# A ring for gathered rows with 144 places in place of 128 (graph network, two layers)

## What was changed

`RING`, the number of places in the ring, goes from 8 bodies to 9, that is from 128 items to 144. The constants behind it follow: `RG`, groups in the ring, 32 to 36; `RB`, bodies in the ring, 8 to 9; `TURNS`, full turns of the ring, 6 to 5; `REST`, items behind the last full turn, 64 to 112. Buffers laid out behind the ring in SBUF move up by 2048 columns. The count that VectorE gives at L837, `RG - EARLY // G`, goes from 24 to 28.

```diff
-RING = 8 * BODY
+RING = 9 * BODY
 RG = RING // G
 RB = RG // STEPS
 TURNS = NI // RING
 REST = NI % RING
```

## What the kernel has to compute

```python
w = mlp2(edge_attr_8) + mlp2(edge_attr_16)                       # per edge, 64 values
alpha = ((x @ Wq)[dst] * w * (x @ Wk)[src]).reshape(E, 8, 8).sum(-1) / sqrt(8) * edge_weight[:, None]
out = segment_sum(alpha[..., None] * (x @ Wv)[src].reshape(E, 8, 8), dst) / 32
x = layernorm(x + out)
x = layernorm(x + attention(attention(x, src, dst), src, dst))
```

## Baseline

| | |
|---|---|
| time, median of 3 runs | 2746.9 us (2744.93 to 2747.68) |
| profiled execution: its own time | 2749.66 us |
| profiled execution: span | 2747.8 us |
| busy share of the span: TensorE, VectorE, ScalarE, GpSimd | 70%, 68%, 53%, 61% |
| mean granted TensorE clock | 0.758 of full speed |
| fetches into the ring (L487): count, busy, mean | 832, 863.6 us, 1038 ns |
| idle time of GpSimd ahead of them, and most of it until | 609.0 us; L887 of VectorE's queue, 342.2 us |
| first and last fetch start | 96.6 us, 1547.8 us |

### One profiled run, no edit

The page is one execution under the profiler, slowest core; times in us unless marked ns, Lnnn a source line. Parts: engine busy times, 40 slices in busy tenths (PEclk is TensorE's granted clock), DMA queues, the critical chain, the costliest instruction groups (busy, mean ns, idle before and its releaser), DMA issues. The chain is left out here.

```text
span 2747.8 us, 47863 instructions
## 1 busy us (share of the span) xinstructions
PE 1934.0 (70%) x11350; PEld 1052.7 (38%) x11352; DVE 1858.8 (68%) x4115; ACT 1458.4 (53%) x2545; POOL 1689.0 (61%) x1309
## 2 busy tenths in 40 slices
PE   5466666667999999999988536666667365666665
PEld 3233333335666666666666421111111111111122
DVE  4544444435777777777766668888886688888874
ACT  1133333334445444444434218787878277777784
POOL 7588400004777777777777418777778177777774
PEclk7555555558999999999977658887778778877777
DMA  2255444443333333333333521112222202222000
GB/s 57 79 209 207 188 168 168 171 177 107 95 92 94 93 92 93 93 93 93 93 89 88 178 116 43 52 74 84 84 84 84 84 1 84 84 84 84 0 0 12
DMA packets 95716, 265.82 MB, mean 97 GB/s; under 512 B 35823, under 2 KB 59791, under 8 KB 87167
## 3 DMA queue, kind: packets, MB, share of 16 engines
q1 hardware_dynamic: 67486, 206.99, 20.2%
q0 software_dynamic: 28128, 57.66, 8.1%
HBM read 176.68 MB, written 87.86 MB: 96 GB/s over the span
## 5 line engine op out<-in xcount | busy, mean ns | idle before, releaser
L487 POOL DMA_INDIRECT edge_mem<-table,edge_mem x832 | 863.6, 1038 | 609.0 <-DVEq L887 342.2
L528 POOL TENSOR_TENSOR node_mem<-node_mem 128x896 f32<-128x896 f32 x350 | 727.0, 2089 | 197.1 <-ACT node_mem L614 141.2
L623 ACT ACTIVATE ps<-node_mem 128x448 f32<-128x448 f32 x700 | 435.8, 623 | 166.2 <-POOL node_mem L528 92.0
L1028 DVE SCALAR_TENSOR_TENSOR node_mem<-ps,edge_mem 128x448 f32<-128x448 f32 x700 | 407.9, 616 | 164.9 <-ACT ps L623 107.4
L614 ACT ACTIVATE node_mem<-node_mem 128x448 f32<-128x448 f32 x700 | 457.8, 655 | 0.0
L1298 PE MATMUL ps<-node_mem 128*64 128x448 f32 x700 | 296.5, 724 | 170.1 <-DVE node_mem L1028 130.7
L1003 DVE SCALAR_TENSOR_TENSOR ps<-edge_mem,node_mem,ps 128x448 f32<-128x448 f32 x672 | 415.2, 679 | 0.0
L1298 PE MATMUL ps<-node_mem,x 128*64 128x448 f32 x700 | 281.3, 684 | 175.3 <-DVE node_mem L1028 135.3
L1181 PE MATMUL ps<-node_mem 128*128 128x100 bf16 x1612 | 255.4, 273 | 156.8 <-issue 152.3
L1208 PE MATMUL ps<-edge_mem,node_mem 128*128 x2496 | 314.1, 204 | 64.6 <-PEq L1201 42.3
L560 ACT COPY edge_mem<-ps 128x400 f32<-128x400 f32 x416 | 169.9, 530 | 339.1 <-PE ps L1181 339.1
(11 more groups left out here) (218 smaller groups left out, 2178.2 us busy)
## 6 DMA issues: line engine op xcount, KB each, us to landing
c_dram<-edge_mem SPq DMA_DIRECT2D x52, 1600.0 KB
edge_mem<-c_dram SPq DMA_DIRECT2D x14, 5600.0 KB, 15.8
node_mem<-ds_dram SPq DMA_DIRECT2D x104, 256.0 KB
node_mem<-attrs SPq DMA_DIRECT2D x836, 12.0 KB
edge_mem<-table,edge_mem POOLq DMA_INDIRECT x832
table<-edge_mem SPq DMA_DIRECT2D x5, 320.0 KB, 3.9
x<-x SPq DMA_DIRECT2D x1, 768.0 KB
out<-edge_mem SPq DMA_DIRECT2D x1, 768.0 KB
```

Of the source, the lines that this page charges most:

```text
L487: g.indirect_dma_start(ring[:, i % RING, :], None, table, bass.IndirectOffsetOnAxis(src_e[:, i:i + 1], 0)).then_inc(g_sem[q % 4], 16)
L528: g.tensor_tensor(t_s[:, k % 3, :, :], t_s[:, k % 3, :, :], n_s[:, bb % 2, :, :], ALU.subtract).then_inc(sub_done, 1)
L623: a.activation(e_ps(k)[:, h, :], t_s[:, k % 3, h, :], ACT.Exp, bias=as02[:, h, hi:hi + 1], scale=0.8).then_inc(exp_done, 1)
L1028: v.scalar_tensor_tensor(by_win(p_s[:, k % 2, h, :]), by_win(e_ps(k)[:, h, :]), BIG, cblk[bb % NS3][:, :, hi, :], ALU.min, ALU.mult).then_ ...
```

## Timing with the edit

Faster: a run takes 0.64% less time than it did.

The kernel with 144 places takes 2730.64 us (median of 6 runs, 2727.37 to 2733.62); before, run beside it, took 2748.39 us (6 runs, 2744.93 to 2750.03). The ratio is 0.9936, with a 95% interval of 0.9923 to 0.9949: 17.75 us, or 0.64%, faster. The profiled execution after has a span of 2731.8 us, 16.0 us shorter than before.

What follows compares the result with a forecast made beforehand. The prediction took GpSimd's fetches to pace the edge stage once the reserve ran out. Sixteen fetches leaving it, 20 to 20.6 us, less about 3 us, gave 2746.9 - 17 = 2729.9 us, predicted as 2730, range 2723 to 2741.

Steps and rivals of the forecast that it cites:

- GpSimd is slower than VectorE over the stage, and the reserve covers the difference: Edge stage: GpSimd fetches a group in 5.15 us, VectorE takes one in about 4.2 while 32 reserve groups last.
- The extra fetches are free in the counting stage: Counting stage: GpSimd stands idle from 340 to 480 us, so 16 more fetches there cost nothing.
- Sixteen fetches at 1.25 to 1.29 us, less 3 us, make 17 us: Edge stage: 16 fetches leaving save 20 to 20.6 us; about 3 us off for slower fetches when VectorE isn't starved.
- The reserve runs out at about 1380 us, four more groups last some 23 groups longer, and 11 groups stay starved: End of edge stage: some 11 of 208 groups remain paced by fetches, so nearly the whole saving reaches the end.
- Five turns of nine bodies in place of six of eight cost nothing: VectorE's loop over the ring: fewer, longer full turns with unchanged program text per step, put at zero.
- The way to the other side, a longer node stage through another clock: Node stage, 1148 us: another granted clock makes it 2% longer (23 us), giving 2753 us; chance of slower 0.04.

## Looking back

### Why the prediction was right

The main cause: the end of the edge stage was paced by GpSimd's fetches, and the longer ring moved 16 of them out of that stage into the counting stage, where GpSimd has idle time. The kernel went from 2748.39 to 2730.64 us. Three experiments show it. With the ring of 144 places kept but only 128 of them handed out, the time went back to that of before (2746.44 us, ratio 1.0001). With 112 handed out it rose by another 19.6 us (2766.67). With the ring left at 128 places and 16 fetches left out of the edge stage it fell by 18.7 us (2728.39), the same gain without any change of the ring.

- **GpSimd is slower than VectorE over the stage, and the reserve covers the difference.** Right. Up to the slow stretch VectorE took a group in about 4.2 us against 5.15 us for its four fetches, and fell to GpSimd's pace when the reserve of fetched groups was gone. With the long ring and one fetch left out in every fourth group of the edge stage (43 in all) it never fell to that pace, and the kernel took 2718.68 us.
- **The extra fetches are free in the counting stage.** Right. GpSimd executed 36 instructions in place of 20 between 275 and 340 us and was idle again from 340 on, TensorE issued 265 matmuls in that window both times, and VectorE read the first group (L883) at 638.8 us (639.7 before); in the profiles of all six kernels measured this start lies between 636.8 and 640.1, so the 0.9 us mean nothing.
- **Sixteen fetches at 1.25 to 1.29 us, less 3 us, make 17 us.** Right in kind, with the 3 us too large: VectorE needed 18.1 us less between the first group and the last, and the time fell by 17.75 us. The 3 us were taken off because fetches run faster while VectorE starves, and the trace has that. GpSimd's fetches from 1380 to 1440 us (count; busy us, mean ns; idle us before, where "issue" means that GpSimd waited for nothing that the profile shows), before, when VectorE starved:

```profile
L487 POOL DMA_INDIRECT edge_mem<-table,edge_mem x48 | 46.1, 961 | 14.6 <-issue 14.3 <-DMA edge_mem<-table,edge_mem 0.3
```

and after, when it did not:

```profile
L487 POOL DMA_INDIRECT edge_mem<-table,edge_mem x47 | 46.5, 990 | 14.3 <-issue 12.2 <-DMA edge_mem<-table,edge_mem 1.8 <-DVEq L887 0.3
```

  The mean fetch is 961 ns against 990, and from start to start 1.26 us against 1.29. The stage as a whole gives the size: from the first fetch behind the idle time (644.1 us both times) to the last (1547.8 and 1529.0) GpSimd needed 18.8 us less, so of the 20 to 20.6 us of 16 fetches 1.2 to 1.8 us were lost, about half of what was taken off. In the profiled executions the node stage was then 3.0 us longer than before, without a cause that these runs show; that the forecast of 17 us was met to within 1 us is in part luck. Why a fetch takes longer beside a busy VectorE was not tried.
- **The reserve runs out at about 1380 us, four more groups last some 23 groups longer, and 11 groups stay starved.** This step was off, without harm. The reserve ran out at 1354 us, so 39 groups were starved and not 34, and the change moved that point by 25 groups, leaving 14. Had the reserve outlasted the stage, the gain would have been cut off; as 14 groups stay starved, all 16 fetches counted. What was left to win is known from the kernel with 43 fetches fewer: another 10.6 us in the time.
- **Five turns of nine bodies in place of six of eight cost nothing.** Right: with these turns and this layout, but only 128 of the 144 places handed out, the kernel is level with before (2746.44 us).
- **The way to the other side, a longer node stage through another clock.** It did not come. The forecast put this stage at 1148 us, which is too short: from its first instruction (L963) to the end it took 1190.4 us before and 1193.4 after; in the four other kernels measured it took 1189.9 to 1191.9. The 3.0 us are the difference between the 19.0 us gained at the start of the node stage and the 16.0 us of the span. After is the longest of the six, but the kernel with the short ring and 16 fetches fewer, whose edge stage ends almost alike (1536.9 and 1538.4 us), has the shortest, so no effect of the change is shown here.

One row points to GpSimd's own pace of issuing, and not to the transfer, as the limit: in the starved stretch the DMA engines were busy for 0.34 of the time (1400 to 1450 us, before), while GpSimd went from fetch to fetch with 0.30 us between them. No run changed the size of a fetch, so this is read from the trace and not shown by an experiment. The Trainium skill, DMA: Bandwidth & Descriptors, section "SWDGE vs HWDGE vs iDMA", says that for DMAs issued from GpSimd one of its cores computes the descriptors in software. The trace agrees in that each fetch occupies GpSimd for about 0.95 us. The same section of the Trainium skill adds that VectorE can lock GpSimd out of the memory where it writes descriptors, in VectorE's two-port modes; 990 against 961 ns per fetch would fit, but no run here separates it.

### What to carry to other kernels

Where a producer is slower than its consumer over a stage but has idle time ahead of it, each place more in the buffer between them moves one unit of its work out of the stage, and is worth nearly the producer's time for that unit (about 1.13 us a fetch here, 18.1 / 16, where GpSimd starts one every 1.25 to 1.29 us), as long as the consumer still starves at the end. Look at the end of the stage, not at its mean: over most of this one fetched groups lay ready (up to 1354 us before the change), and only the last windows and the last group's timeline show who ends it. The price of a further place can be read ahead by leaving out some of the producer's work, and the limit of the gain by leaving out more.

### What the runs showed of the hardware

From 1380 to 1440 us a fetch occupied GpSimd for 961 ns on average where VectorE starved and for 990 ns where it ran at its full pace, with the same 0.30 us between fetches. Over longer stretches it was 988 ns (1000 to 1300 us, before, full pace) against 960 (1400 to 1525 us, before, starved). Single windows scatter: with 43 fetches left out the mean from 1380 to 1440 us was 967 ns beside a VectorE at full pace, so the cause stays open. The mean granted TensorE clock followed the supply of rows: from 1400 to 1450 us it was 0.80 of full speed before, where VectorE starved, 0.97 after, and from 1450 to 1500 us 0.90 after and 0.97 with 43 fetches left out.
